# GpSimd adds two heads' weights in a product-key layer; SyncE copies tile columns by DMA

## The edit

In each half, the weights of the first two heads are added by GpSimd (`add_pair`), and TensorE transposes their sum once (`pair_turn`) in place of each of the two. `mexp` has four buffers, and slots for several pieces of TensorE's work are set anew. The copies of a tile's 128 columns of `xnT` and `x2T` move from GpSimd to DMAs that SyncE issues in one list with the stores. The padding of `xnT` and its memset go.

```diff
-OUT_SLOTS = (5, 7, 8, 9)
-D_SLOTS = (0, 3, 5, 8)
-TURN_SLOTS = (4, 6)
-SCORE_SLOTS = (2, 3)
+OUT_SLOTS = (6, 7, 8, 9)
+SUM_SLOTS = (5, 11)
+D_SLOTS = (0, 2, 4, 8)
+TURN_SLOTS = (3, 7)
+SCORE_SLOTS = (1, 2)
+TURNS = 2 * NA - 2
+FREES = {0: -4, 1: -3, 2: -1, 3: 0, 5: 4, 6: 1, 7: 2, 8: 3, 9: 5, 11: 8}
-        mexp = [wk(HALF) for _ in range(2)]
+        mexp = [wk(HALF) for _ in range(4)]
 # SyncE
+            def copy_xn(t, q):
+                need(sp, S["sim_mm"], t - 1)
+                sp.dma_start(xn_tile[q], xnT[:, bass.ds(t * P, P)]).then_inc(S[f"xn_in{q}"], 16)
+            def copy_x2(t, q):
+                need(sp, S["out_mm"], t - 1)
+                sp.dma_start(x2_tile[q], x2T[:, bass.ds(t * P, P)]).then_inc(S[f"x2_in{q}"], 16)
...
+                    store(t - 2, p)
+                    copy_xn(t + AHEAD, 1 - p)
+                    copy_x2(t, p)
 # GpSimd
+            def add_pair(t, hf):
+                pool.wait_ge(S["a_exp"], t * (2 * NA) + hf * NA + 2)
+                a, b = hf * NA % 4, (hf * NA + 1) % 4
+                g.tensor_tensor(mexp[b], mexp[a], mexp[b], ALU.add).then_inc(S["a_sum"], 1)
             def tile(t, q, first, then=None):
                 products(t, 0)
                 if comes(t + 1):
                     pool.wait_ge(S["cand_ok"], t + 2)
+                add_pair(t, 0)
                 products(t, 1)
                 add_heads(t, 0)
                 if comes(t + 2):
                     split_scores(t + 2, q)
-                if comes(t + AHEAD):
-                    copy_xn(t + AHEAD, 1 - q)
-                copy_x2(t, q)
+                add_pair(t, 1)
...
                 add_heads(t, 1)
 # TensorE
+            def pair_turn(t, hf):
+                pe.wait_ge(S["a_sum"], 2 * t + hf + 1)
+                sum_up(mexp[(hf * NA + 1) % 4], hf, False, False).then_inc(S["a_turned"], 1)
...
+                    if n in SUM_SLOTS:
+                        pair_turn(t, SUM_SLOTS.index(n))
...
-                    if n:
+                    if n and (n - 1) % NA > 1:
                         a_turn(t, q, n - 1)
 # ScalarE, a_weight
-                need(act, S["a_turned"], t * (2 * NA) + n - 1)
-                f(mexp[n % 2], ps[:, n % RING, :], ACT.Exp, bias=nbias[q][:, h:h + 1]).then_inc(S["a_exp"], 1)
+                if n in (4, 10):
+                    act.wait_ge(S["a_sum"], 2 * t + n // NA + 1)
+                else:
+                    need(act, S["a_turned"], t * TURNS + FREES[n])
+                f(mexp[n % 4], ps[:, n % RING, :], ACT.Exp, bias=nbias[q][:, h:h + 1]).then_inc(S["a_exp"], 1)
```

More of the change, by code:

```diff
@@ L175, in program @@
         x2T = sb("x2T", [P, T])
-        xnT = sb("xnT", [P, T + P])
+        xnT = sb("xnT", [P, T])
         arena = sb("arena", [P, 4 * T + B * LP + WORK])
@@ L262, in program @@
             "dve_step", "dve_setup", "setup_pe", "setup_act", "act_vec", "phi0_ok", "x_turned", "xT_done", "fence",
-            "passed", "cand_ok",
+            "passed", "cand_ok", "a_sum",
             "y_full", "sq_done", "var_full", "var_ln", "rs_done", "norm_done", "vT_turned", "v_done",
@@ L276, in program @@
             "xn_hi_ok", "xn_lo_ok", "hid_full", "hid_done",
-            "xn_in", "x2_in", "sim_mm", "sim_evac", "split_ok", "sp_turned", "sp_evac", "tau_ok", "gap_ok", "gap_exp",
+            "xn_in0", "xn_in1", "x2_in0", "x2_in1", "sim_mm", "sim_evac", "split_ok", "sp_turned", "sp_evac", "tau_ok", "gap_ok", "gap_exp",
             "sum_ok", "ln_ok", "bias_ok", "uv_sub", "uv_exp", "a_fill", "a_pen", "a_acc", "a_exp", "a_turned",
@@ L332, in _, with store @@
             rows = out.rearrange("b l e -> (b l) e")
-            with sp.Fori(0, TILES // 2) as i:
+            def copy_xn(t, q):
[4 more added lines that the diff above has]
+                sp.dma_start(x2_tile[q], x2T[:, bass.ds(t * P, P)]).then_inc(S[f"x2_in{q}"], 16)
+            def store(t, q):
+                sp.wait_ge(S["res_ok"], t + 1)
+                sp.dma_start(rows[bass.ds(t * P, P), :], res[q]).then_inc(S[f"stored{q}"], 16)
+            sp.wait_ge(S["x2_done"], CHUNKS)
+            sp.wait_ge(S["xn_done"], CHUNKS)
+            for t in range(AHEAD):
+                copy_xn(t, t % 2)
+            for t in range(2):
+                copy_xn(t + AHEAD, 1 - t % 2)
+                copy_x2(t, t % 2)
+            with sp.Fori(1, TILES // 2 - 2) as i:
                 for p in range(2):
                     t = i * 2 + p
-                    sp.wait_ge(S["res_ok"], t + 1)
-                    sp.dma_start(rows[bass.ds(t * P, P), :], res[p]).then_inc(S[f"stored{p}"], 16)
+                    store(t - 2, p)
+                    copy_xn(t + AHEAD, 1 - p)
+                    copy_x2(t, p)
+            for t in range(TILES - 4, TILES):
+                store(t - 2, t % 2)
+                if comes(t + AHEAD):
+                    copy_xn(t + AHEAD, 1 - t % 2)
+                copy_x2(t, t % 2)
+            for t in range(TILES - 2, TILES):
+                store(t, t % 2)
             for p in range(2):
@@ L351, in _ @@
             for n, (dst, val) in enumerate(((mean_m[:, :], 1.0 / E), (ones_m[:, :], 1.0), (half_neg[:, :], -0.5),
-                             (kpad[0:64, :, 64:128], 0.0), (kpad[64:128, :, 0:64], 0.0), (xnT[:, T:], 0.0),
+                             (kpad[0:64, :, 64:128], 0.0), (kpad[64:128, :, 0:64], 0.0),
                              (pads[:, :, 0:PAD], 0.0), (pads[:, :, LP - PAD:LP], 0.0))):
@@ L401, in _ @@
             fence(pool, STAGES)
[L403 to L409, removed]
             def split_scores(t, q):
@@ L475, in tile @@
                     rsqrt(t - 1, 1 - q)
-            copy_xn(0, 0)
-            copy_xn(1, 1)
             split_scores(0, 0)
@@ L483, in _ @@
             split_scores(1, 1)
-            copy_xn(2, 0)
             shift(0, 0)
@@ L530, in _ @@
             pe.wait_ge(S["w_in"], 16 * n_loads)
-            pe.wait_ge(S["pool_const"], 8)
+            pe.wait_ge(S["pool_const"], 7)
             turn(ps[:, 4, 0:NVEC], vrows, ident[0:NVEC, 0:NVEC])
@@ L685, in scores @@
                 if half == 0:
-                    pe.wait_ge(S["xn_in"], t + 1)
+                    pe.wait_ge(S[f"xn_in{q}"], 8 * (t - q) + 16)
                 keys = slice(256 * half, 256 * half + 256)
@@ L721, in a_turn @@
                 hf = n // NA
-                if n % NA == 0:
+                if n % NA == 2:
                     need(pe, S["ct_used"], 2 * t + hf - 1)
                 pe.wait_ge(S["a_exp"], t * (2 * NA) + n + 1)
-                sum_up(mexp[n % 2], hf, n % NA == 0, False).then_inc(S["a_turned"], 1)
+                sum_up(mexp[n % 4], hf, n % NA == 2, False).then_inc(S["a_turned"], 1)
+            def pair_turn(t, hf):
+                pe.wait_ge(S["a_sum"], 2 * t + hf + 1)
+                sum_up(mexp[(hf * NA + 1) % 4], hf, False, False).then_inc(S["a_turned"], 1)
             def d_fill(t, q, k):
@@ L747, in outputs @@
                 if part == 3:
-                    pe.wait_ge(S["x2_in"], t + 1)
+                    pe.wait_ge(S[f"x2_in{q}"], 8 * (t - q) + 16)
                     turn(ps[:, 7, 0:P], x2_tile[q], ident[:, :], start=False, stop=True).then_inc(S["out_mm"], 1)
@@ L776, in tile @@
                         a_fill(t + 1, 1 - q, n + 2 - 2 * NA)
-                    if n:
+                    if n and (n - 1) % NA > 1:
                         a_turn(t, q, n - 1)
-                    elif not first:
+                    elif not n and not first:
                         a_turn(t - 1, 1 - q, 2 * NA - 1)
@@ L1063, in _ @@
             dve.wait_ge(S["ident_ok"], 1)
-            dve.wait_ge(S["pool_const"], 8)
+            dve.wait_ge(S["pool_const"], 7)
             v.tensor_scalar(centre[:, :], ident[:, :], 1.0 / E, None, ALU.subtract)
```

## What the kernel has to compute

```python
xn = rmsnorm(x, gamma)
q = (xn @ wq.T).reshape(B, N, 2, 8, 64).transpose(2, 0, 1, 3, 4)
sim = einsum('pbnhd,hkpd->pbnhk', q, keys)          # 2 x 32 scores per head
sx, ix = top_k(sim[0], 16); sy, iy = top_k(sim[1], 16)
all_scores = sx[..., :, None] + sy[..., None, :]    # 256 pairs per head
scores, pk = top_k(all_scores, 16)                  # the 16 best experts
h = gelu(einsum('bnd,bnhkd->bnhk', xn, table_down[indices])) * softmax(scores)
out = einsum('bnhk,bnhkd->bnd', h, table_up[indices])
x = layernorm(x + out)
```

## Where the time went without the edit

| what | before |
|---|---|
| time, median of 3 | 869.22 us (866.52 to 873.17) |
| profiled execution: time, span | 871.65 us, 869.9 us |
| granted TensorE clock, mean | 0.973 of full |
| TensorE matmul busy | 804.9 us (93%) |
| ScalarE busy | 705.2 us (81%) |
| VectorE busy | 640.1 us (74%) |
| GpSimd busy | 386.3 us (44%) |
| chain of waits, share of TensorE | 79% |

### Profiler output for the unedited kernel

How to read it: one execution, slowest core, us unless ns; L and a number is a source line. 1 busy time by engine, 2 the same in 40 slices (tenths; PEclk the granted TensorE clock), 3 DMA queues, 4 the chain that set the end, 5 groups by cost and what they waited for, 6 DMA issues and landing times.

```text
span 869.9 us, 19155 instructions
## 1 busy us (share of the span) xinstructions
PE 804.9 (93%) x4531; PEld 614.1 (71%) x4531; DVE 640.1 (74%) x3425; ACT 705.2 (81%) x1239; POOL 386.3 (44%) x507
## 2 busy tenths in 40 slices
PE   5896899989867899999999999988999999999997
PEld 5332555756425678888888888866788888888886
DVE  3456566872057289999999999922999999999982
ACT  3786363455586899999999999868999999999996
POOL 1100005413121356656656557623566566565652
PEclk9998999999987999999999999999999999999999
DMA  8000000000000000000000000000000000000000
GB/s 216 1 0 0 0 1 0 0 1 0 0 0 1 1 1 5 5 6 3 3 6 3 3 6 5 5 7 0 2 5 8 3 3 6 3 3 6 3 4 10
DMA packets 13976, 7.23 MB, mean 8 GB/s; under 512 B 1372, under 2 KB 13808, under 8 KB 13936
## 3 DMA queue, kind: packets, MB, share of 16 engines
q1 hardware_dynamic: 13936, 6.78, 2.9%
HBM read 4.68 MB, written 2.10 MB: 8 GB/s over the span
## 4 chain that ended last, share of the span: by engine, by line
PE 79%; DVE 8%; ACT 7%; issue 3%; DMA 1%; SPq 1%; POOL 0%; DVEq 0%; ACTq 0%; POOLq 0%
PE ps L514 25%; PE ps L511 14%; PE ps L704 11%; PE ps L710 9%; PE ps L746 6%; PE ps L655 3%; PE ps L679 2%; PE ps L681 2%; PE ps L680 2%; ACT arena L864 1%; ACT arena L868 1%; DVE arena L1112 1%; PE ps L603 1%; DMA arena<-in_x 1%; PE ps L647 1%
## 5 line engine op out<-in xcount | busy, mean ns | idle before, releaser
L514 PE MATMUL ps<-ident,arena 128*128 128x128 f32 x1933 | 295.4, 275 | 9.2 <-DMA arena<-in_x 8.9
L514 PEld LDWEIGHTS ps<-ident,arena 128*128 128x128 f32 x1933 | 243.5, 142 | 51.4 <-issue 8.4
L979 ACT ACTIVATE arena<-ps,arena 128x512 f32<-128x512 f32 x384 | 276.8, 721 | 1.9 <-PE ps L710 1.6
L972 ACT ACTIVATE arena<-ps,arena 128x512 bf16<-128x512 f32 x384 | 274.3, 715 | 2.5 <-PE ps L704 1.8
L704 PE MATMUL ps<-sel,att_lo 128*128 128x512 f32 x384 | 192.5, 502 | 1.2 <-ACT arena L979 0.7
L439 POOL TENSOR_TENSOR arena<-arena 128x512 f32<-128x512 f32 x128 | 131.6, 1050 | 105.4 <-DVE arena L1266 100.2
L710 PE MATMUL ps<-arena,neg_ident 128*128 128x512 bf16 x384 | 146.9, 383 | 8.2 <-ACT arena L972 8.2
L1334 DVE SCALAR_TENSOR_TENSOR arena<-ps,arena 128x512 f32<-128x512 f32 x128 | 95.8, 749 | 48.8 <-PE ps L511 48.3
L448 POOL TENSOR_TENSOR arena<-arena 128x512 f32<-128x512 f32 x64 | 81.8, 1278 | 90.8 <-DVE arena L1334 90.8
L704 PEld LDWEIGHTS ps<-sel,att_lo 128*128 128x128 f32 x384 | 73.2, 191 | 18.7 <-ACT arena L979 13.0
L746 PEld LDWEIGHTS ps<-up,arena 128*128 128x128 f32 x512 | 76.1, 191 | 8.3 <-DVE arena L1341 2.0
(11 more groups left out here) (188 smaller groups left out, 1417.8 us busy)
## 6 DMA issues: line engine op xcount, KB each, us to landing
arena<-in_x SPq DMA_DIRECT2D x4, 512.0 KB, 6.2
out<-arena SPq DMA_DIRECT2D x32, 64.0 KB, 1.6
arena<-in_table_down SPq DMA_DIRECT2D x1, 512.0 KB
arena<-in_ffn_wq SPq DMA_DIRECT2D x1, 512.0 KB, 7.1
w<-in_W SPq DMA_DIRECT2D x2, 256.0 KB, 6.0
up<-in_table_up SPq DMA_DIRECT2D x1, 512.0 KB, 6.7
wsq<-in_squares SPq DMA_DIRECT2D x1, 320.0 KB
arena<-in_keys SPq DMA_DIRECT2D x2, 64.0 KB
```

Of the source, the lines that this page charges most:

```text
L514: return mm(dst, src, idn, is_transpose=True, start=start, stop=stop, skip_group_check=True)
L972: f(pen[n % 2], ps[:, n % RING, :], ACT.Relu, bias=cutb[q][:, h:h + 1], scale=-BIG).then_inc(S["a_pen"], 1)
L979: f(mexp[n % 2], ps[:, n % RING, :], ACT.Exp, bias=nbias[q][:, h:h + 1]).then_inc(S["a_exp"], 1)
```

## Timing with the edit

Change in run time: +3.1%.

| what | before | after |
|---|---|---|
| time, median of 4 | 870.55 us | 897.16 us (896.88 to 898.46) |
| ratio to before | 1 | 1.0307, 95% interval 1.0267 to 1.0347 |
| profiled execution: time, span | 871.65 us, 869.9 us | 898.46 us, 896.7 us |
| TensorE matmul busy | 804.9 us | 784.6 us |
| VectorE busy | 640.1 us | 690.3 us |

The kernel became 3.1% slower: 26.6 us more where 21 us less was forecast.

The account below looks back on a forecast made before the run. TensorE was taken to bound the tile loop at 16.45 us per tile; 0.90 us less gives 15.55, in-order waits make it 15.8. So 32 x 0.65 = 21 us off 869 us: 848 us, range 835 to 863.

Parts of the forecast that it names:

- GpSimd has room: GpSimd in the tile loop: busy 10.25 us of a tile, with 2.56 us of additions near 12.8 us, below any likely period.
- VectorE was put at 15.4 us of a tile: VectorE in the tile loop: its busy share makes 15.4 us of a tile, one of three engines meeting near 15.5 us.
- The rival: GpSimd's sums and later shift come late, 1.28 us onto the path, net 0.38 us more per tile, 881 us; slower: 0.09.
- TensorE's saving: TensorE per tile: 8 matmuls fewer at 0.112 us, 0.90 us off, 16.45 to 15.55 us; 0.65 us of it kept.
- The DMA copies: SyncE's copies are requested about a tile ahead of use, so their latency was expected to be hidden; no size given.

## Afterwards

### Why the prediction was wrong

**The main cause.** The forecast was 848 us and the result 897 us, 3.1% slower than before. GpSimd's added reads of SBUF hold VectorE: a VectorE operation with two SBUF inputs that starts while GpSimd runs a 128x512 two-input operation of 1.28 us does not get through until that one ends. The four such operations of the chain that prepares the next tile's exponentials, eight columns each, rose from 0.78 to 2.78 us a tile, a tile from 16.45 to 17.37 us, and VectorE became the full engine (157.05 of 160 us). The time went with the additions: with them replaced by fills of about the same GpSimd time, which read nothing, the kernel took 868.0 us, 1.0004 of before against 1.0307; with one-column additions it took 860.1 us (0.9896). So 3.0 of the 4.1 points between 0.9896 and 1.0307 go with the additions as reads. The last 1.1 points belong to the fills' time and to the holds that it still brings: GpSimd's subtraction that splits the scores came late enough to hold the chain's first operation, 1.08 us on average against 0.17 with one-column additions, and the fill held the chain's last one, 0.64 against 0.15 us. These were not parted. The two-input additions alone, unused, made the old kernel 1.0362 times as long. VectorE was not full there (151.17 of 160 us): ScalarE waited for the end of the drawn-out chain, 41.2 us over the loop against 17.2 us before.

The Trainium skill, "SBUF — State Buffer", section "Who interferes with whom", has the rule: a VectorE instruction with two SBUF inputs contends with a GpSimd instruction that reads SBUF, not with one that only writes it. The traces agree: during the addition such an operation took 1.06 us and ended with it, during the fill 0.14 us.

**"GpSimd has room" was true and not enough.** The forecast put GpSimd at 12.8 us of a tile and took its additions as free. Its busy time was 113.34 / 160 x 17.37 = 12.3 us, and between 380 and 540 us no engine waited for its results. The step that failed was to price the additions on GpSimd alone. VectorE was put at 15.4 us of a tile as a fixed number, with nothing for what GpSimd's reads would do to it; it came to 17.05 us.

**The rival named the right engine and the wrong mechanism.** Slower was put at 9%, by late GpSimd sums, 881 us. The sums were not late. Lateness appeared only in the two trials that cut or delayed GpSimd's operations: with its long operations in quarters (896.1 us, 1.0293), or with its splitting subtraction made to wait for VectorE's chain (889.1 us, 1.0225), the four operations became shorter, to 1.27 us and to about 1.0 us a tile. But GpSimd's `shift`, the subtraction ahead of the two gated heads' exponentials, then kept ScalarE waiting, 17 to 18 us over the loop, and its products kept VectorE waiting, 17 to 20 us. So neither trial gave back much, and neither prices the holds.

**TensorE's saving was there, but smaller in the end.** The forecast took 0.90 us a tile off TensorE and expected 0.65 us to be kept. The 0.90 us was somewhat high: 25% of the chain of waits was divided by 1,933 matmuls, but the line has 256 more, of the split scores; over all 2,189 it is 0.10 us each, 0.8 us a tile. With one-column additions, which leave all the rest of the change in place, a tile took 16.11 us: 0.34 us less than before, about half of the 0.65 us. TensorE was then busy 158.29 of 160 us, 15.94 us of a tile where 15.55 us was forecast. ScalarE waited for TensorE's sums, which free the four `mexp` buffers, for 15.1 us over the loop, a wait that the trace of before does not list; that this is the whole rest is not shown.

**The DMA copies cost nothing, as forecast.** With them alone the kernel took 869.8 us, ratio 0.9993 (0.9961 to 1.0024); in the changed kernel a copy lands 1.8 us after its issue, and between 380 and 540 us no engine waited for one.

### What to carry to other kernels

An operation that reads SBUF and is moved to GpSimd can have a price on VectorE as well: before moving it, list VectorE's operations with two SBUF inputs that run at the same time, and ask above all for chains of short dependent ones that another engine waits for. In a profile this wait is no idle time: it appears as longer durations of tiny instructions, so compare the mean duration of the same line before and after. A queue with room is no proof that its work is free.

### What the runs showed of the hardware

- A 128x8 VectorE operation of 0.15 us lasted up to 1.27 us, and all 88 long ones in the loop of the changed kernel ended within 0.12 us of the end of the GpSimd operation that they met. The gate on heads 6 and 7, with one input in PSUM, was not held: it has 746 ns on average after and 749 ns before, and the 56 that began inside a GpSimd operation of over 1.2 us took 0.73 to 0.75 us.
- During GpSimd fills the chain's operations with two SBUF inputs kept their 0.14 to 0.15 us, but an SBUF-to-SBUF `TENSOR_SCALAR` of VectorE with one input was held: 0.64 us on average in the kernel with fills, against 0.15 us with one-column additions.
- Four GpSimd additions of 128 columns take 1.71 us, one of 512 columns takes 1.28 us: here cutting an operation shortened the holds and cost a third more of GpSimd's time.
